# Expert biases in a macaron block: added by VectorE from repeated rows, with one more slot of lag and all slots written out

### What is the reference?

```python
x = x + 0.5 * ffn(layernorm(x))
x = x + attention(layernorm(x))      # 16 heads of 64, rope, causal, 512 positions
x = x + 0.5 * ffn(layernorm(x))

def ffn(t):                           # D = 128, F = 512, 8 experts
    route_prob = softmax(t @ switch_w + switch_b)
    for e in range(8):
        h = gelu(t @ w1[e] + b1[e])
        y = h @ w2[e] + b2[e]
        out = where(argmax(route_prob) == e, y, out)
    return out * max(route_prob)
```

### Which lines change?

Both biases are loaded repeated over all 128 partitions (2 MB and 0.5 MB), and VectorE adds them: `b1` as it moves the hidden layer from PSUM to SBUF, where ScalarE then does the GELU in place, and `b2` as it moves the down projection, which now alternates between two banks. The cast of x to its high part goes from VectorE to ScalarE. TensorE's transposes of the GELU's output and its down projection each come one slot later than before, all 40 slots are written out, and in the first stage GpSimd makes the low parts of the six attention weight chunks before its first scatter instead of between scatters.

```diff
-        onesr = sb("onesr", [2, 128], f32r)
...
-        b1s = sb("b1s", [2, EX * F], f32r)
-        b2s = sb("b2s", [2, EX * D], f32r)
+        b1w = sb("b1_wide", [128, EX * F])
+        b2w = sb("b2_wide", [128, EX * D])
...
         bS, bJ, bT, bO, bY = bank[0:3], bank[3], bank[4:6], bank[6], bank[7]
+        bD = [bO, bY]
...
@@ -359,12 +356,7 @@
 
         def stepped(engine, step, lag):
 
-            for j in range(RING):
-                step(j, j)
-            with engine.Fori(1, SLOTS // RING - 1) as t:
-                for s in range(RING):
-                    step(t * RING + s, s)
-            for j in range(SLOTS - RING, SLOTS + lag):
+            for j in range(SLOTS + lag):
                 step(j, j % RING)
 
         def tile_at(j, lo=0):
@@ -399,13 +391,12 @@
                 nc.tensor.transpose(bJ[:, 0:128], XS[s][:, XN:XN + D], ident[:, :]).then_inc(e_tx, 1)
             def hidden(j, s, ex):
                 e.wait_ge(e_xs, J + j + 1)
-                wait(e, e_g, J + j - 1)
+                wait(e, e_hb, J + j - 1)
                 s = s % 2
                 hi, lo = w1s[:, 0, ds(ex * F, F)], w1s[:, 1, ds(ex * F, F)]
                 nc.tensor.matmul(bS[s][:, :], XH[s][:, :], hi, start=True, stop=False)
                 nc.tensor.matmul(bS[s][:, :], XH[s][:, :], lo, start=False, stop=False)
-                nc.tensor.matmul(bS[s][:, :], XL[s][:, :], hi, start=False, stop=False)
-                nc.tensor.matmul(bS[s][:, :], onesr[:, :], b1s[:, ds(ex * F, F)], start=False, stop=True).then_inc(e_h, 1)
+                nc.tensor.matmul(bS[s][:, :], XL[s][:, :], hi, start=False, stop=True).then_inc(e_h, 1)
             def hidden_T(j, s):
                 e.wait_ge(e_g, J + j + 1)
                 wait(e, e_ge, J + j - 1)
@@ -415,73 +406,86 @@
                 last.then_inc(e_gt, 1)
             def down(j, s, ex):
                 e.wait_ge(e_ge, J + j + 1)
-                wait(e, e_o, J + j)
+                wait(e, e_yb, J + j - 1)
                 for c in range(FC):
-                    nc.tensor.matmul(bY[:, 0:D], GT[s % 4][:, 128 * c:128 * c + 128],
-                                     w2s[:, ds(ex, 1), c, :].rearrange("p o d -> p (o d)"), start=(c == 0), stop=False)
-                nc.tensor.matmul(bY[:, 0:D], onesr[:, :], b2s[:, ds(ex * D, D)], start=False, stop=True).then_inc(e_y, 1)
+                    last = nc.tensor.matmul(bD[s % 2][:, 0:D], GT[s % 4][:, 128 * c:128 * c + 128],
+                                            w2s[:, ds(ex, 1), c, :].rearrange("p o d -> p (o d)"), start=(c == 0), stop=(c == FC - 1))
+                last.then_inc(e_y, 1)
             tx(0, 0)
-            ex = {}
+            ex = {0: expert_of(nc.tensor, 0)}
             def step(j, s):
-                if not isinstance(j, int) or j + 1 < SLOTS:
+                if j + 1 < SLOTS:
                     tx(j + 1, (s + 1) % RING)
-                if s == 0 and tile_at(j):
-                    ex[0] = expert_of(nc.tensor, j)
                 if tile_at(j):
-                    hidden(j, s, ex[s])
-                if s < 2 and tile_at(j - 2):
-                    ex[(s - 2) % RING] = expert_of(nc.tensor, j - 2)
-                if tile_at(j - 1):
-                    hidden_T(j - 1, (s - 1) % RING)
-                if s < RING - 1 and tile_at(j + 1):
-                    ex[s + 1] = expert_of(nc.tensor, j + 1)
+                    hidden(j, s, ex[j])
                 if tile_at(j - 2):
-                    down(j - 2, (s - 2) % RING, ex[(s - 2) % RING])
-            stepped(nc.tensor, step, 2)
+                    hidden_T(j - 2, (s - 2) % RING)
+                if tile_at(j + 1):
+                    ex[j + 1] = expert_of(nc.tensor, j + 1)
+                if tile_at(j - 3):
+                    down(j - 3, (s - 3) % RING, ex[j - 3])
+            stepped(nc.tensor, step, 3)
 
         def experts_dve(e, k):
             J = k * SLOTS
-            def split(j, s):
+            def x_low(j, s):
+                e.wait_ge(e_xh, J + j + 1)
+                nc.vector.tensor_tensor(XL[s % 2][:, :], bJ[:, 0:128], XH[s % 2][:, :], ALU.subtract).then_inc(e_xs, 1)
+            def biased(j, s, ex):
+                e.wait_ge(e_h, J + j + 1)
+                wait(e, e_gt, J + j - 3)
+                nc.vector.tensor_tensor(G[s % 4], bS[s % 2][:, :], b1w[:, ds(ex * F, F)], ALU.add).then_inc(e_hb, 1)
+            def y_biased(j, s, ex):
+                e.wait_ge(e_y, J + j + 1)
+                if k or j >= 4:
+                    e.wait_ge(e_sc[s % 4], 16 * (uses(k, j, 4) - 1))
+                nc.vector.tensor_tensor(OUT[s % 4], bD[s % 2][:, 0:D], b2w[:, ds(ex * D, D)], ALU.add).then_inc(e_yb, 1)
+            def last(j, s):
+                nc.vector.tensor_copy(out_tok[s % 4][:, :], XS[s][:, TOK:TOK + 1].bitcast(i32))
+                e.wait_ge(e_yb, J + j + 1)
+                nc.vector.scalar_tensor_tensor(OUT[s % 4], OUT[s % 4], XS[s][:, GATE:GATE + 1], XS[s][:, XX:XX + D],
+                                               ALU.mult, ALU.add).then_inc(e_o, 1)
+            x_low(0, 0)
+            ex = {0: expert_of(nc.vector, 0)}
+            def step(j, s):
+                if tile_at(j - 4):
+                    y_biased(j - 4, (s - 4) % RING, ex[j - 4])
+                if j + 1 < SLOTS:
+                    x_low(j + 1, (s + 1) % RING)
+                if tile_at(j):
+                    biased(j, s, ex[j])
+                if tile_at(j + 1):
+                    ex[j + 1] = expert_of(nc.vector, j + 1)
+                if tile_at(j - 4):
+                    last(j - 4, (s - 4) % RING)
+            stepped(nc.vector, step, 4)
+
+        def experts_act(e, k, high=None):
+            J = k * SLOTS
+            def x_high(j, s):
                 e.wait_ge(e_tx, J + j + 1)
                 wait(e, e_h, J + j - 1)
-                nc.vector.tensor_copy(XH[s % 2][:, :], bJ[:, 0:128])
-                nc.vector.drain()
-                nc.vector.tensor_tensor(XL[s % 2][:, :], bJ[:, 0:128], XH[s % 2][:, :], ALU.subtract).then_inc(e_xs, 1)
-            def last(j, s):
-                e.wait_ge(e_y, J + j + 1)
-                if k or not isinstance(j, int) or j >= 4:
-                    e.wait_ge(e_sc[s % 4], 16 * (uses(k, j, 4) - 1))
-                nc.vector.tensor_copy(out_tok[s % 4][:, :], XS[s][:, TOK:TOK + 1].bitcast(i32))
-                nc.vector.scalar_tensor_tensor(OUT[s % 4], bY[:, 0:D], XS[s][:, GATE:GATE + 1], XS[s][:, XX:XX + D],
-                                               ALU.mult, ALU.add).then_inc(e_o, 1)
-            split(0, 0)
+                nc.scalar.activation(XH[s % 2][:, :], bJ[:, 0:128], ACT.Copy).then_inc(e_xh, 1)
+            x_high(0, 0)
             def step(j, s):
-                if not isinstance(j, int) or j + 1 < SLOTS:
-                    split(j + 1, (s + 1) % RING)
-                if tile_at(j - 2):
-                    last(j - 2, (s - 2) % RING)
-            stepped(nc.vector, step, 2)
-
-        def experts_act(e, k, high=None):
-            J = k * SLOTS
+                if j + 1 < SLOTS:
+                    x_high(j + 1, (s + 1) % RING)
+                if high and 1 <= j <= NCH - EX:
+                    high(EX + j - 1)
+                if tile_at(j - 3):
+                    t = (s - 3) % RING
+                    e.wait_ge(e_gt, J + j - 2)
+                    wait(e, e_y, J + j - 6)
+                    nc.scalar.activation(GT[t % 4], bT[t % 2][:, :], ACT.Copy).then_inc(e_ge, 1)
+                if tile_at(j):
+                    e.wait_ge(e_hb, J + j + 1)
+                    nc.scalar.activation(G[s % 4], G[s % 4], ACT.Gelu_apprx_tanh).then_inc(e_g, 1)
+            stepped(nc.scalar, step, 3)
+
+        def experts_pool(e, k, dst, low=None):
+            for c in range(EX, NCH if low else EX):
+                low(c)
             def step(j, s):
-                if high and isinstance(j, int) and 1 <= j <= NCH - EX:
-                    high(EX + j - 1)
-                if tile_at(j):
-                    e.wait_ge(e_h, J + j + 1)
-                    wait(e, e_gt, J + j - 3)
-                    nc.scalar.activation(G[s % 4], bS[s % 2][:, :], ACT.Gelu_apprx_tanh).then_inc(e_g, 1)
-                if tile_at(j - 1):
-                    t = (s - 1) % RING
-                    e.wait_ge(e_gt, J + j)
-                    wait(e, e_y, J + j - 4)
-                    nc.scalar.activation(GT[t % 4], bT[t % 2][:, :], ACT.Copy).then_inc(e_ge, 1)
-            stepped(nc.scalar, step, 1)
-
-        def experts_pool(e, k, dst, low=None):
-            def step(j, s):
-                if low and isinstance(j, int) and j < NCH - EX:
-                    low(EX + j)
                 wait_here(e, e_o, k * SLOTS + j + 1)
                 nc.gpsimd.indirect_dma_start(
                     dst, bass.IndirectOffsetOnAxis(ap=out_tok[s % 4][:, :], axis=0), OUT[s % 4], None,
@@ -941,6 +945,8 @@
```

(25 more changed lines are left out.)

### Where does the old version spend its time?

The page is one execution under the profiler, slowest core; times in us unless marked ns, Lnnn a source line. Parts: engine busy times, 40 slices in busy tenths (PEclk is TensorE's granted clock), DMA queues, the critical chain, the costliest instruction groups (busy, mean ns, idle before and its releaser), DMA issues.

```text
span 1256.7 us, 24071 instructions
## 1 busy us (share of the span) xinstructions
PE 1070.1 (85%) x7698; PEld 742.5 (59%) x7699; DVE 646.1 (51%) x1816; ACT 614.6 (49%) x1628; POOL 526.5 (42%) x489
## 2 busy tenths in 40 slices
PE   2419999389999999999999999999999999649997
PEld 1316777256666666666666666666666666427775
DVE  6652222256556556656656665665665555322221
ACT  1103333056565666656656556665655666313332
POOL 5654333163445354354444435435544534013332
PEclk9999999689999999999999999999999999859999
DMA  6642221000010010011001001001101101032220
GB/s 181 193 125 85 62 60 50 18 10 26 19 43 18 20 59 20 25 44 35 19 27 52 18 27 52 26 18 44 35 19 33 38 20 41 26 85 63 61 61 20
DMA packets 51198, 58.88 MB, mean 47 GB/s; under 512 B 9424, under 2 KB 36855, under 8 KB 50963
## 3 DMA queue, kind: packets, MB, share of 16 engines
q1 hardware_dynamic: 39010, 37.27, 10.4%
q0 software_dynamic: 6544, 12.87, 3.1%
q10 hardware_dynamic: 5536, 7.37, 2.0%
HBM read 41.51 MB, written 17.13 MB: 47 GB/s over the span
## 4 chain that ended last, share of the span: by engine, by line
PE 77%; ACT 7%; issue 4%; DVE 4%; DMA 2%; POOL 2%; POOLq 2%; ACTq 1%; DVEq 1%; SPq 0%
PE scores L586 14%; PE bank L615 12%; PE bank L604 11%; PE bank L420 6%; PE bank L632 4%; PE bank L413 4%; PE bank L560 3%; ACT payload L817 3%; PE scores L408 3%; ACT V L823 3%; PE bank L562 2%; PE bank L561 2%; PE bank L572 2%; PE scores L399 2%; PE scores L405 2%
## 5 line engine op out<-in xcount | busy, mean ns | idle before, releaser
L865 POOL TENSOR_TENSOR raw<-raw,rope 128x512 f32<-128x512 f32 x128 | 163.3, 1276 | 322.6 <-DVE raw L723 322.6
L817 ACT ACTIVATE payload<-bank 128x512 f32<-128x512 f32 x320 | 179.0, 596 | 157.7 <-PE bank L604 157.3
L713 DVE TENSOR_REDUCE nmax<-scores 128x2 f32<-128x1024 f32 (+3 forms) x256 | 204.6, 820 | 39.1 <-PE scores L591 39.1
L586 PE MATMUL scores<-k_roped,q_roped 64*128 64x512 f32 (+3 forms) x1024 | 202.4, 482 | 0.5 <-POOL q_roped L869 0.3
L722 DVE TENSOR_TENSOR raw<-bank,rope 128x512 f32<-128x512 f32 x128 | 88.5, 692 | 192.5 <-PE bank L562 189.6
L615 PE MATMUL bank<-payload,V 128*64 128x384 f32 (+2 forms) x1280 | 152.3, 384 | 0.0
L869 POOL TENSOR_TENSOR k_roped<-raw 128x512 f32<-128x512 f32 x64 | 81.9, 1279 | 99.4 <-PE scores L591 92.9
L803 ACT ACTIVATE PB<-scores,nmax 128x384 f32<-128x384 f32 (+1 forms) x256 | 118.0, 473 | 10.3 <-DVE nmax L713 1.3
L615 PEld LDWEIGHTS bank<-payload,V 128*64 128x64 f32 x1280 | 81.8, 136 | 60.0 <-issue 45.8
L586 PEld LDWEIGHTS scores<-k_roped,q_roped 64*128 64x128 f32 x1024 | 77.8, 186 | 55.6 <-issue 55.0
L604 PE MATMUL bank<-ident,PB 128*128 128x128 f32 x512 | 73.3, 281 | 39.4 <-ACT V L823 35.9
(11 more groups left out here) (150 smaller groups left out, 2081.0 us busy)
## 6 DMA issues: line engine op xcount, KB each, us to landing
rinv_wide<-rinv_rows_d SPq DMA_DIRECT2D x128, 128.0 KB, 2.9
payload<-routed_rows SPq DMA_DIRECT2D x80, 129.0 KB, 2.0
payload<-x_after_ffn SPq DMA_DIRECT2D x16, 256.0 KB, 3.8
routed_rows<-pad SPq DMA_DIRECT2D x16, 129.0 KB, 5.3
payload<-in_L_attn_x SPq DMA_DIRECT2D x8, 256.0 KB, 8.0
raw<-in_L_ffn_w ACTq DMA_DIRECT2D x8, 256.0 KB, 5.0
routed_rows<-pad ACTq DMA_DIRECT2D x8, 129.0 KB, 3.9
rope<-const_rope SPq DMA_DIRECT2D x1, 1024.0 KB
```

Of the source, the lines that this page charges most:

```text
L586: nc.tensor.matmul(S[:, s + h, c0:c0 + 128 * nb], QT[par][rows, 128 * qt:128 * qt + 128], KT[par][rows, 0:128 * nb], start=True, stop=False)
L713: last = nc.vector.tensor_reduce(nmax[n % 2][:, :, qt], S[:, s:s + 2, c0:c0 + 128 * nb], AX.X, ALU.max, negate=True)
L817: nc.scalar.activation(to, src, ACT.Copy).then_inc(s_pt, 1)
L865: nc.gpsimd.tensor_tensor(S_, S_, rope[:, o + 1, :], ALU.mult)
```

### How fast was the old version?

| what | value |
|---|---|
| time, median of 3 (lowest to highest) | 1259.59 us (1257.51 to 1262.5) |
| profiled execution, its time | 1258.55 us |
| its span | 1256.7 us |
| busy share PE / DVE / ACT / POOL | 85% / 51% / 49% / 42% |
| granted TensorE clock, mean | 0.971 |
| scatters of the first expert stage, first to last start | 108.7 to 229.4 us |
| scatters of the second expert stage | 1130.5 to 1250.6 us |
| TensorE busy in 1130 to 1160 us, clock there | 30.00 us, 1.00 |
| VectorE, ScalarE busy in 1130 to 1160 us | 8.44 us, 11.67 us |
| ScalarE's op of 128x512 in the expert stage, mean | 597 ns |

### What did the forecast say?

The prediction took TensorE to bound both expert stages; 1259.6 - 47 + 4 + 5 + 2 - 5 + 1 gave 1219.6 us, stated as 1217 us because the 0.10 us taken off was cautious, 8 in 10 between 1203 and 1233 us.

### What happened to the run time?

New time over old: 0.936, so faster.

The changed kernel took 1179.08 us (median of 4 runs, 1177.61 to 1180.31), where the kernel before took 1259.15 us beside it (median of 4): a ratio of 0.936, 95% interval 0.9338 to 0.9383.

The account below looks back on a forecast made before the run.

Parts of the forecast that it names:

- What bounds the stage: In both expert stages, TensorE is busy for the whole 3.11 us slot and every other engine waits for it.
- VectorE's wide add: In each expert slot, VectorE's add of 512 columns from PSUM takes 0.69 us.
- The forecast's way to a slower kernel: In expert slots, register loads and longer hand-overs make VectorE's turn the limit at 3.2 us: about 1270 us; slower 0.05.
- What the two bias matmuls cost: In each expert slot they hold TensorE 0.43 and 0.26 us; 0.59 us counted as saved, 47 us over 80 slots.
- address arithmetic that would stay: Part of the hidden bias matmul's 0.43 us on TensorE may remain; 0.10 us a slot taken off the gain.
- the round trip over ScalarE: From x's transpose over ScalarE's cast and GT copy to the down matmuls, 1.4 us; perhaps 0.05 us a slot lost (4 us).
- draining one more slot: At the end of each expert stage one more slot of lag drains, +5 us for both.
- the wide loads: Ahead of the router, 2.6 MB of repeated bias rows load instead, perhaps +1 us.
- Taking the bias work off GpSimd: Ahead of the router, bias work on GpSimd, in the chain until about 29.1 us, goes away: -5 us.
- GpSimd's late start of scattering: In the first expert stage GpSimd starts scattering only after six low parts, +2 us.

### Why was the prediction wrong: right side, half the size?

**What bounds the stage: right.** A slot is the work on 128 rows, 40 of them in each of the two expert stages. The forecast said that TensorE sets the slot and would still set it. It was busy for all 40 us from 1100 to 1140 us after the change, as for all 30 from 1130 to 1160 us before, and VectorE's wide add took 691 ns against the forecast 0.69 us. The forecast's way to a slower kernel, VectorE's turn growing to 3.2 us, did not come: VectorE was busy for 30.4 of the 40 us, and TensorE did not wait for it in a steady slot.

**What the two bias matmuls cost: the step that failed.** The forecast let them hold TensorE for at most 0.69 us a slot, the time from each one's start to the next instruction's start (0.43 and 0.26 us), took 0.10 us off for address arithmetic that would stay, and so arrived at 0.59 us and a slot of about 2.5 us. So the term was mis-sized: measured were 0.93 to 0.94 us, with the slot going from 3.10 or 3.11 to 2.17 us, and 0.96 us for the two matmuls by themselves. This is the main cause of the result, and it was isolated: with only the two matmuls left out of the old kernel, loop, lag and VectorE's work untouched, most slots fell to 2.13 to 2.15 us and the time from 1257.2 to 1190.8 us. Leaving out the hidden layer's alone brought the slot to 2.54 us, so it had cost 0.56 us and, by difference, the other 0.40 us. What the start-to-start step does not contain is the delay ahead of the bias matmul and behind the one that follows it. In the old kernel's slot that began at 1154.15 us:

```profile
1154.55 0.39 PE L406 MATMUL scores<-w1s,xh 128*128 x1
1154.78 0.40 PE L407 MATMUL scores<-w1s,xl 128*128 x1
...
1156.02 1.06 PE L420 MATMUL bank<-w2s,payload 128*128 x8
```

The third hidden matmul (L407) was followed 0.32 us later by the bias matmul (at 1155.10), where the one before it was followed after 0.23 us. Over the whole stretch from the third hidden matmul to the GELU transposes it was 0.75 us before and 0.23 us after, and from the down matmuls to the next transpose 1.24 us before (0.98 + 0.26) and 0.92 us after. The last 0.10 us stood behind the instructions that followed the bias matmuls: from the GELU transposes to the down matmuls it was 0.49 and became 0.44 us, from the transpose of x to the first hidden matmul 0.08 and 0.03 us.

**Why two such small matmuls were so dear: they had two rows.** With the same matmuls padded with zeros from 2 rows to 128, same result, same columns, the kernel took 1213.7 us instead of 1257.2 and the slot 2.45 us instead of 3.10. So 0.65 us of the 0.96 us that both cost was the change between 128 rows and 2, and 0.31 us the matmuls themselves. In the old trace the weight load of the hidden layer's two rows began only with its own matmul, 0.36 us idle ahead of it, and the next load of 128 rows stood 0.24 us idle; with 128 rows every load ran under the matmul ahead. The trace called this idle time "issue", and the prediction took part of the 0.43 us for address arithmetic that would stay. None showed: the register addresses were the same with 128 rows, and both loads followed without idle time. The Trainium skill, page TensorEngine Tiling (Array Packing), section Tiling Modes (Key Properties), says that "changing tiling mode (not just tile) drains the TensorE" and lists modes of 128, 64 and 32 rows. The weight loads agree with a drain of that kind at the change to two rows and back; that the chip ran the two-row matmul in a mode of fewer rows is not shown by any run here. The Trainium skill, page TensorE: Matmul & The Clock Gate, section Why this matters for your kernels, says that a single matmul over 32 rows takes the same time as one over 128; here, with 2 rows and between neighbours of 128 rows, the pair cost 0.65 us a slot more than with 128.

The old kernel's attention has the same step with 64 rows. There a load of 64 rows, after one of 128 rows whose matmul has 512 columns, starts 0.56 us after it (0.55 us is the median of 123 such places), where the next load of 128 rows started after 0.23 us:

```profile
605.53 0.19 PEld L562 LDWEIGHTS bank<-xTb,wqk 128*128 128x128 f32 x1
606.09 0.30 PEld L586 LDWEIGHTS scores<-k_roped,q_roped 64*128 64x128 f32 x4 [0.37 <-issue]
```

So the idle time is not peculiar to two rows or to the bias matmuls; but this load also has a wait on a semaphore, and no run isolates it there.

**Writing the slots out: left out of the sum, and worth about 20 us beside the shorter slot.** Alone on the old kernel it brought 4 us (1258.5 to 1254.4 us), and the two expert stages of its trace were no shorter (305.5 against 305.4 us), so a trace of before shows almost nothing of it. Once both bias matmuls were left out and a slot was 2.14 us, the old form had two long slots in every eight (3.3 to 4.0 us and 2.5 to 3.0 us). With that kernel's slots written out the two stages took 233.8 in place of 240.2 us, and with the expert's number also read once a slot on TensorE, ahead of the down projection, 219.4 us; the median time went from 1190.8 to 1184.6 and 1172.3 us. Both come with the change; that the changed kernel, with its longer lag, would lose as much without them was not run. In the old slot the stalls they cause were mostly hidden; that the two-row waits hid them is an inference, not a run.

**VectorE's adds and the longer lag: a small cost, near the forecast.** The forecast charged 4 us for the round trip over ScalarE and 5 us for draining one more slot. The kernel without bias, with the slots written out and one read a slot, but a lag of two and the old split of the work, has a span of 1169.0 us; the changed one 1175.8 us, so the two together, with the wide loads and GpSimd's order, cost about 7 us. In the two expert stages it is 7.9 us (219.4 against 227.3 us): about 4 us between the first and the last transpose of x, with a slot of 2.17 us against 2.13 us, and 4 us behind the last. What lengthens the slot was not isolated.

**The start: missed, small.** Taking the bias work off GpSimd was to win 5 us and the wide loads to cost 1 us; the first expert stage began 0.5 us earlier, which is within the spread: in the other kernels' traces it began between 93.2 and 95.2 us. The chain of waits of the changed kernel, start us, us, what:

```profile
27.84 0.86 ACTq L985
28.74 10.89 ACTq L986
39.67 0.64 ACT w1s L973
```

ScalarE's queue reaches the issue of the w2 load at 28.74 us, 3.2 us earlier than before (31.89 us), but that issue now takes 10.89 us where it took 8.33 us, so the routing goes on at 39.67 us instead of 40.27 us. The share of busy DMA engines in the first 60 us rose from 0.67 to 0.78; that the 2.5 MB of repeated rows lengthened the issue is likely but was not run by itself. GpSimd's late start of scattering, forecast at 2 us, shows as a single wait of 0.9 us, of VectorE for a buffer, while TensorE went on.

In sum: the forecast's sum, 1219.6 us, lay about 40 us too high. In the expert stages it had 36 us to win (47 less 4, 5 and 2), and 78 us were won. Of the difference of 42 us, 30 us are the price of the two matmuls (0.96 us a slot is 77 us, not 47), 3 us are charges that came out smaller (7.9 us, not 11), and the remaining 9 us are an unpriced rest, of which the longer slots at the old kernel's loop turns are about 2 us; the other 7 us stay open. Against that, the start brought 0.5 us where 4 us were forecast, and the stretch between the stages came out 2.2 us shorter, within its spread.

### What carries over to other kernels?

Price an instruction by the whole stretch between its neighbours, with the idle time ahead of it and ahead of the next weight load, and not from its start to the next start; a pair of neighbours of the same kind elsewhere in the slot gives what the stretch would be without it. A bias matmul over two rows between matmuls of 128 rows was a poor bargain here: padding it with zeros to 128 rows keeps the result and won 44 us for a few lines of memset. Taking both off TensorE and writing the slots out won 80 us. The padded matmuls with the slots written out and one read a slot were not run; at 0.31 us a slot on top of 1172.3 us they would be at about 1197 us, an estimate. When a slot gets shorter, look again at what its length had hidden (loop turns, register reads ahead of their use): writing out was worth 4 us at 3.10 us a slot and, with the reads moved, 18 to 21 us at 2.14 us.

### What did the runs show of the hardware?

- A matmul with a stationary operand of 2 rows between ones of 128 rows had its weight load start 0.55 us after the load before it, and the next load 0.42 us after that; with 128 rows both steps were 0.22 to 0.23 us. In attention a load of 64 rows behind one of 128 rows started 0.55 us after it.
- TensorE's register reads from SBUF went with "issue" idle of 0.2 to 0.5 us ahead of a group of matmuls; in the kernel with slots of 2.13 us those with the additional reads were longer by about 0.8 us and 0.5 us, and with one read a slot this was gone.
- ScalarE's GELU on 512 columns took 631 ns in place in SBUF and 597 ns from PSUM.
